# Moving entries of the slot tables of a transformer block by one or two slots

## What was changed

Entries of the three tables move by one or two slots. The order of the stages on TensorE and their banks stay as they are, and so does the work. On TensorE `norm0` to `k1` move by one slot, `v01` and `v2` by two, `M0` stays at 25, and everything from `xn2T0` to `down2` moves by two. Readers on VectorE move by one slot as far as `root_end`, later ones by two (`rows_add` and `rows_bn` by one). On ScalarE `attnT0` to `attnT1` and `xn2-0`, `xn2-1` move by one, most others by two, `M0` stays at 26 and now stands between `xn2-1` and `xn2-2`, and `xn-0` to `xn-2` move by one.

```diff
--- before.py
+++ after.py
@@ -304,20 +304,20 @@
                       "xn": 3})
         TWICE = ("q0", "q1", "k0", "k1", "rank")
 
-        PE_AT = {0: ["xnT0"], 1: ["xnT1"], 2: ["M1"], 3: ["norm0"], 4: ["norm1"], 5: ["norm2"], 6: ["q0"], 7: ["q1"],
-                 10: ["attnT0"], 11: ["attnT1"], 13: ["proj01"], 14: ["proj2"], 15: ["k0"], 16: ["k1"], 18: ["v01"],
-                 19: ["v2"], 25: ["M0"], 26: ["xn2T0"], 27: ["xn2T1"], 29: ["router"], 30: ["gate0"], 32: ["up0"],
-                 33: ["rank"], 34: ["gate1"], 36: ["up1"], 39: ["down01"], 40: ["down2"]}
-        ACT_AT = {1: ["xnT0"], 2: ["xnT1"], 3: ["M1"], 11: ["attnT0", "upper0"], 12: ["attnT1"], 13: ["upper1"],
-                  19: ["v01"], 20: ["v2", "upper2"], 22: ["upper3"], 23: ["xn2-0"], 24: ["xn2-1"], 25: ["xn2-2"],
-                  26: ["M0"], 27: ["xn2T0"], 28: ["xn2T1"], 31: ["tanh0"], 35: ["tanh1"], 42: ["store"],
-                  43: ["xn-0"], 44: ["xn-1"], 45: ["xn-2"]}
-        DVE_AT = {0: ["pieces1"], 4: ["norm0"], 5: ["norm1"], 6: ["norm2"], 8: ["q0"], 9: ["q1"], 10: ["turned0"],
-                  14: ["proj01"], 15: ["proj2"], 16: ["moments"], 17: ["k0", "root"], 18: ["k1", "root"],
-                  19: ["turned1", "root"], 20: ["root"], 21: ["root"], 22: ["root_end"], 24: ["pieces0"],
-                  26: ["rows_add"], 27: ["rows_bn"], 30: ["router"], 31: ["chosen"], 33: ["ffn0"], 34: ["rank"],
-                  35: ["rows_root"], 36: ["rows_root"], 37: ["ffn1", "rows_root"], 38: ["rows_root"],
-                  39: ["rows_root"], 40: ["rows_end"], 41: ["down01", "down2"]}
+        PE_AT = {0: ["xnT0"], 1: ["xnT1"], 2: ["M1"], 4: ["norm0"], 5: ["norm1"], 6: ["norm2"], 7: ["q0"], 8: ["q1"],
+                 11: ["attnT0"], 12: ["attnT1"], 14: ["proj01"], 15: ["proj2"], 16: ["k0"], 17: ["k1"], 20: ["v01"],
+                 21: ["v2"], 25: ["M0"], 28: ["xn2T0"], 29: ["xn2T1"], 31: ["router"], 32: ["gate0"], 34: ["up0"],
+                 35: ["rank"], 36: ["gate1"], 38: ["up1"], 41: ["down01"], 42: ["down2"]}
+        ACT_AT = {1: ["xnT0"], 2: ["xnT1"], 3: ["M1"], 12: ["attnT0", "upper0"], 13: ["attnT1"], 14: ["upper1"],
+                  21: ["v01"], 22: ["v2", "upper2"], 24: ["upper3", "xn2-0"], 25: ["xn2-1"], 26: ["M0"], 27: ["xn2-2"],
+                  29: ["xn2T0"], 30: ["xn2T1"], 33: ["tanh0"], 37: ["tanh1"], 44: ["store", "xn-0"],
+                  45: ["xn-1"], 46: ["xn-2"]}
+        DVE_AT = {0: ["pieces1"], 5: ["norm0"], 6: ["norm1"], 7: ["norm2"], 9: ["q0"], 10: ["q1"], 11: ["turned0"],
+                  15: ["proj01"], 16: ["proj2"], 17: ["moments"], 18: ["k0", "root"], 19: ["k1", "root"],
+                  20: ["turned1", "root"], 21: ["root"], 22: ["root"], 23: ["root_end"], 24: ["pieces0"],
+                  27: ["rows_add"], 28: ["rows_bn"], 32: ["router"], 33: ["chosen"], 35: ["ffn0"], 36: ["rank"],
+                  37: ["rows_root"], 38: ["rows_root"], 39: ["ffn1", "rows_root"], 40: ["rows_root"],
+                  41: ["rows_root"], 42: ["rows_end"], 43: ["down01", "down2"]}
 
         def owner(n, name):
 
```

## The program it belongs to

```python
h = _L0_tok_ref(...)                                   # 16 x 256 x 256
h = jnp.concatenate([h, _L0_txt_ref(x_txt, W, b)], axis=1)
h = h + _L0_attn_ref(_layernorm(h, axis=-1), w_qkv, w_out, b_out)
h = h + _L0_ffn_ref(_layernorm(h, axis=-1), router_w, router_bias, up_proj, gate_proj,
                    down_proj, sh_gate, sh_up, sh_down)
# _L0_attn_ref, for each of 16 heads
scores = jnp.einsum('bhqd,bhkd->bhqk', q, k) / math.sqrt(D_HEAD)
probs = jax.nn.softmax(scores, axis=-1)
out = jnp.einsum('bhqk,bhkd->bhqd', probs, v)
```

## Baseline

| | |
|---|---|
| time, median of 3 runs | 1665.24 us |
| profiled execution: its own time, and its span | 1670.89 us, 1669.2 us |
| TensorE busy / VectorE / ScalarE / GpSimd | 1130.7 / 1111.1 / 652.1 / 385.7 us |
| mean granted TensorE clock | 0.881 |
| one period in steady state | 61.44 us (the `rank` product L1284 begins at 702.78 and at 764.22 us) |
| one maximum (L1080), mean of 768 | 0.552 us |
| one exponential (L709), mean of 768 | 0.493 us |
| a matmul of L1320 / L1333, mean | 0.344 / 0.338 us |

### Profiler output for the unedited kernel

One profiled execution on the slowest core, in us unless ns is written; L12 is line 12 of the kernel. 1 busy time (PEld: TensorE's weight loads), 2 busy tenths in 40 slices (PEclk: granted clock), 3 DMA queues, 4 the chain that ended last, 5 costly groups with the idle time before them and its releaser, 6 DMA issues. The chain is left out here.

```text
span 1669.2 us, 25180 instructions
## 1 busy us (share of the span) xinstructions
PE 1130.7 (68%) x7074; PEld 647.1 (39%) x7075; DVE 1111.1 (67%) x3140; ACT 652.1 (39%) x1551; POOL 385.7 (23%) x404
## 2 busy tenths in 40 slices
PE   0222236788888889889889889889685788885000
PEld 0222222334444444444444444444343566664000
DVE  8999537567777777877877777877435344443444
ACT  1010011455555555555555555555461333332000
POOL 0000022102122222222212212211111122223776
PEclk9966567899999999999999999999897899999555
DMA  3000142223223223224223233322421434433676
GB/s 140 26 26 26 39 95 75 67 73 101 64 86 103 65 82 106 69 77 106 72 84 96 74 86 81 86 73 72 121 89 59 131 126 128 130 126 110 204 203 175
DMA packets 116837, 156.48 MB, mean 94 GB/s; under 512 B 31361, under 2 KB 94977, under 8 KB 116737
## 3 DMA queue, kind: packets, MB, share of 16 engines
q1 hardware_dynamic: 80432, 89.16, 20.0%
q0 software_dynamic: 15360, 41.96, 7.9%
q10 hardware_dynamic: 20944, 24.12, 4.4%
HBM read 89.46 MB, written 65.14 MB: 93 GB/s over the span
## 5 line engine op out<-in xcount | busy, mean ns | idle before, releaser
L1080 DVE TENSOR_REDUCE mx<-bank 128x1 f32<-128x384 f32 x768 | 409.6, 552 | 223.2 <-PE bank L1320 216.0
L709 ACT ACTIVATE EX<-bank 128x384 f32<-128x384 f32 x768 | 370.8, 493 | 402.7 <-PE bank L1333 387.8
L1320 PE MATMUL bank<-KO,QO 96*128 96x384 bf16 x768 | 262.2, 344 | 73.7 <-DVE mx L1080 38.1
L1333 PE MATMUL bank<-QO,KO 99*128 99x384 bf16 x768 | 258.0, 338 | 29.7 <-ACT EX L709 26.0
L1344 PE MATMUL bank<-EX,VP 128*32 128x384 f32 x1536 | 174.1, 527 | 0.8 <-ACT EX L709 0.8
L583 POOL DMA_INDIRECT x_d<-xn,pos x96 | 93.6, 974 | 287.7 <-DVE pos L1036 263.4
L1320 PEld LDWEIGHTS bank<-KO,QO 96*128 96x128 bf16 x768 | 76.7, 100 | 198.9 <-DVE mx L1080 86.8
L1404 PE MATMUL bank<-moe_arena 128*128 x448 | 119.1, 389 | 39.5 <-issue 22.2
L565 POOL TENSOR_TENSOR R<-RC 128x768 f32<-128x768 f32 x32 | 47.0, 1468 | 424.9 <-DVE RC L944 424.9
L1214 PE MATMUL bank<-ssm_arena 64*64 64x64 f32 x1024 | 38.9, 248 | 143.3 <-DVEq L867 143.3
L1152 DVE SCALAR_TENSOR_TENSOR moe_arena<-moe_arena,bank 128x128 f32<-128x128 f32 x112 | 32.2, 287 | 131.3 <-ACT moe_arena L764 131.3
(11 more groups left out here) (187 smaller groups left out, 1962.6 us busy)
## 6 DMA issues: line engine op xcount, KB each, us to landing
qk_d<-TQ SPq DMA_DIRECT2D x64, 288.0 KB, 2.7
moe_arena<-x_d SPq DMA_DIRECT2D x112, 128.0 KB, 2.0
y_d<-moe_arena POOLq DMA_DIRECT2D x112, 128.0 KB, 2.0
QO<-qk_d SPq DMA_DIRECT2D x64, 192.0 KB
KO<-qk_d SPq DMA_DIRECT2D x64, 192.0 KB
QO<-qk_d SPq DMA_DIRECT2D x64, 96.0 KB
KO<-qk_d SPq DMA_DIRECT2D x64, 96.0 KB
h_d<-h ACTq DMA_DIRECT2D x16, 384.0 KB, 2.6
```

The source lines that it names most:

```text
L709: S.activation(EX[:, i % EXN, :], PB[(UNITS * n + i) % 2][:, 0:T], ACT.Exp).then_inc(exp_done, 1)
L1080: V.tensor_reduce(mx[:, t, h:h + 1], PA[(UNITS * b + i) % 3][:, 0:T], AX.X, ALU.max, negate=True)\
L1320: PE.matmul(PA[w % 3][:, 0:T], QO[b % 2][0:OPS, h, t * P:(t + 1) * P], KO[b % 2][0:OPS, h, :], start=True, stop=True).then_inc(a_full, 1)
L1333: PE.matmul(PB[w % 2][:, 0:T], KO[b % 2][0:OPS + 3, h, t * P:(t + 1) * P], QO[b % 2][0:OPS + 3, h, :], start=True, stop=True).then_inc(b_f ...
```

## Measured

Change in run time: +5.5%.

The kernel after takes 1758.36 us (median of 4 runs, 1750.42 to 1762.24), the kernel before beside it 1665.72 us. The ratio is 1.0549, with a 95% interval of 1.0514 to 1.0583: the change costs 92.6 us. The profiled execution has a span of 1757.8 us, where the one of before had 1669.2.

What follows compares the result with a forecast made beforehand. TensorE was taken to set the pace mostly, VectorE in slots 16 to 24. Gains of 0.6 and 0.3 us made 0.9 a period, 13 us over some 15 periods: 1652 us, range 1637 to 1669.

Steps and rivals of the forecast that it cites:

- 0.9 us a period: Whole period: the summed gain of the forecast, over some 15 periods, 13 us.
- its targets: TensorE's waits of `norm0` (9.1 us), `v01` (14.1) and `xn2T1` for `M0` (9.7): 32.9 us, not all expected to come.
- VectorE sets the pace in slots 16 to 24: Slots 16 to 24: VectorE has hardly any gap, so putting `v01` two slots later only moves TensorE's wait.
- 0.6 us a period gained up to slot 25: VectorE's stretch loses one maximum (about 0.5 us) and up to 0.3 of gap; score tiles fill `norm0`'s wait: 0.6 together.
- 0.3 us a period gained behind slot 25: At `xn2T1` the 0.7 us wait for `M0` goes, but `xn2T0` waits some for `xn2-2`: 0.3 counted.
- the way to a loss of 1.5 us a period and 1674 us: Slots 24 to 27: late statistics and crowded ScalarE cost 1.5 us against 0.9 gained, near 1674 us; chance of slower 0.18.
- about equal: End of the period: ScalarE's `xn` stages set the pace, and its time stays about the same.

Runs made afterwards that it cites:

- the first part of the change alone: Entries up to `v2`, their readers and the roots as after, everything from `xn2` on as in the kernel before: 1705.68 us, ratio 1.0216.

## Looking back

### Why the prediction was wrong

The forecast was 1652 us, 13 less than before, from 0.9 us a period; measured were 92.6 us more, 6.9 us a period.

**The main cause.** The change spreads the stages of TensorE out just where it has least to do, in slots 22 to 31, and that costs twice: in waits, and in TensorE's clock. It waits there for VectorE's maxima (0.63 and 1.17 us, 0.71 and 1.34 before), for `M0` (0.52, new) and for the layernorm on ScalarE ahead of `xn2T0` (1.53, where `xn2T1` waited 0.73 before), and is busy for 5.06 of 9.00 us. Behind that its clock is at half for 10.2 us a period, 3.4 before, and `router` and `gate0` take 2.71 and 2.77 us, where they take about 1.5 at full clock. With two thrown-away matmuls in the last of these waits, all others kept, the low clock was back at 3.4 us a period and the time at 1715.16 us: by that 43 of the 92.6 us were clock, and the other 49.6 us are waits, which that kernel still has. With four, no low clock was left in the steady periods and one took 64.81 us, 0.9 of them because four are too long for the wait. By that run the low clock cost 4.4 us of the 68.3 after the change; before it cost 1.5, so 2.9 of the 6.9 us are clock and 4.0 waits. Moving only the entries from `xn2` on cost 86 us, only those ahead of it 38 us.

**That the change would hit its targets: right, and small.** The waits of `norm0` and `v01` fell by 0.3 and 0.4 us a period, and that of `xn2T1` for `M0` went. That VectorE sets the pace in slots 16 to 24, so that the wait of `v01` would partly move, was right too: the waits for maxima are still 0.63 and 1.17 us.

**0.6 us a period gained up to slot 25: half of it.** With the first part of the change alone the waits for maxima fell from 38.1 to 33.7 us, that of `v01` from 14.1 to 8.8 and that of `norm0` from 9.1 to 4.9, 13.9 us together. I had not seen that `M0` and `q0` would now wait, 3.9 and 5.6 us more, `q0` because it lost the cover of the product with the values that stood ahead of it. That leaves 4.4 us, 0.3 a period. The kernel took 1705.68 us all the same, 38 more than before, for what lies behind slot 25: `xn2T0` waited 21.8 us (7.5 before), and up to 35.6 us went with the clock.

**0.3 us a period gained behind slot 25: the step that failed most.** I had seen that `xn2-2` behind `M0` would make `xn2T0` wait, and named it as the way to a loss of 1.5 us a period and 1674 us. That wait is 0.8 us longer than the one it replaced, and putting `xn2-2` back ahead of `M0` gave 36 us, of which 11 were waits and the rest, 25 or so, the clock. Two terms were missing. First, the product with the values (0.8 us on TensorE) stands in every fourth slot, whatever the tables say. `rank` stood in its slot, 33, and waited 0.26 us behind it; moved to 35 it stands in a slot without one and waits 1.03. A shift by two keeps the distance of stages to their readers and breaks their distance to these products. Second, the clock had no term at all. TensorE's idle time of 1.34 us at 750.62 us in the kernel before was in front of me, but not the granted clock behind it: at half for 3.4 us in each period, before any change. The sum had the waits that shrink and none of the new ones, and nothing for the clock, which by itself outweighs the 0.9 us.

**The end of the period "about equal": off by 0.6 us.** TensorE waited for exponentials 0.60 and 0.46 us where it had been 0.17 and 0.46, and the first transpose of the next row came later, since only five slots without stages were left ahead of it instead of seven.

What isn't settled: how the 49.6 us of waits split in detail. By the starts of TensorE's instructions in one period, `xn2T0` less the wait that it replaced makes 0.8 us, `rank` 0.8, `M0` and `q0` 0.6 each, `router` 0.4, the end of the period 0.5, exponentials elsewhere 0.7, and `norm0`, `v01` and the maxima give 1.0 back, 3.4 us in all. These shares are read and were not tried one by one. For `rank` alone it was: moved behind the product with the values, with the two thrown-away matmuls in, it no longer waited, but `down01` waited 0.5 us instead, the clock was low for longer, and the time stayed the same (1714.34 for 1715.16 us). Nor do the runs say what sets where the clock falls and for how long: with the two thrown-away matmuls it fell ahead of them, some 4 us earlier than without.

### What to carry to other kernels

Before stages of a software pipeline are moved, list what stands still (here the products in every fourth slot): a wait costs only what isn't covered, and the cover doesn't move with the table. Look for the stretch where TensorE is thinnest and read the granted clock behind it, microsecond by microsecond; if it already falls there, idle time costs far more than its length (here 11 us of waits carried up to 26 us of clock), so that is the last place in which to spread stages out.

### What the runs showed of the hardware

- The clock fell with no single idle time above 1.53 us: four waits with short score tiles in between left TensorE busy for 5.06 of 9.00 us, and half clock followed. With two thrown-away matmuls ahead of `xn2T0` it had fallen before the last of these waits, with none above 1.17 us in that stretch.
- A kernel with one fixed order of work had periods of different length. With the first part alone they went 62.7, 67.0, 62.7, 67.0, 67.7 us in a row, with 6.8, 13.7, 6.8, 13.7 and 17.1 us at half clock; the kernel before kept to 61.4 to 61.7 us, and the kernel after to 68.3 but for two.
- Before and after alike, a VectorE instruction on 128x3 elements takes 1.46 us instead of 0.15 in the stretch where GpSimd runs a subtraction of 128x768 that lasts 1.47 us (L917 at 746.81 us before, at 784.49 after). The one behind it (L919) takes 1.16 us instead of 0.16, beside GpSimd's second subtraction. After the change both stand just ahead of the maxima for which TensorE waits 0.63 and 1.17 us. That the two engines share something is a guess; it was not tried.
- Four matmuls of 128x384 in fp32 stand as eight in the trace and took 2.58 us at full clock, 0.32 us for each half, where a bf16 one of that width takes 0.17 from start to start.
